# Sorting edges on chip in a two-layer graph network: the addresses of the scattered quads, and the order of TensorE's work around them

## The chip, the cores and the metric

One core of one Trainium2 chip runs the whole program. The metric is the device time of one execution in microseconds, lower is better. Engines are named as in the profile: PE is TensorE's matmuls, PEld its weight loads, DVE is VectorE, ACT ScalarE, POOL GpSimd, SP SyncE.

## The reference, cut to what matters

The model has a graph attention layer and two GraphSAGE convolutions over the same 200,000 edges of 12,500 nodes, each followed by a residual and a layer norm.

```python
edge_index = jnp.stack([src, dst])
x = _layernorm(x + _L0_gnn_ref(x, edge_index, ...), axis=-1)    # sums over edges grouped by src
x = _layernorm(x + _L1_gnn_ref(x, edge_index, ...), axis=-1)    # sums over edges grouped by tgt
```

The attention layer needs a maximum and sums over all edges with the same `src`, which come in no order (`dst` comes sorted). The kernel therefore first writes a list of the edges grouped by the 128-node block of their `src`: NB = 98 blocks. What is changed here lies wholly in the making of that list.

## The kernel before, in words

`window_sort` sorts the 200,000 edges by block. They lie on 125 partitions with 1,600 columns, and are taken in NW = 32 windows of 50 columns (6,250 edges). In each window an edge gets a slot in a small on-chip array, ordered by block, where each block begins at a multiple of four entries (a quad). The array has 128 partitions with 13 quads (WQUADS = 13, 52 columns), and is written to the list in memory by 13 indirect transfers, one for each column of quads. A transfer reads for each partition the address of its quad. That address is the quad's own place in the window plus an offset that depends on the quad's block: a step function of the quad's number, which steps up by `jump[b]` where block b's first quad is reached.

Each engine runs its own written-out order over the windows; semaphores tie them together. For window w (the lines are those of the kernel before):

- PE counts the edges of each block (`count`, L858, 50 small f16 matmuls), then sums the counts (`total`, L868).
- DVE `find_state` (L943 to L963) rounds the totals up to quads and scans them, which gives `first_quad` and, by a subtraction, `jump`. L959 compares all 13 x 98 pairs of quad number and first quad on 128 partitions (`reached`).
- DVE `find_address` multiplies `reached` by `jump` (L973), sums over the 98 blocks (L976) and adds the quad's own place (L980). The last step lets POOL go on (`state_out`), and lets PE overwrite the totals.
- ACT copies the first quads (L820), PE adds the bases of the columns (`add_bases`, L875), ACT and DVE split the bases in a high and a low part (L826, `base_low` L968). SP writes them to memory (L748) and, once they are there, brings them back as two extra partitions of `hot_block` (L751).
- DVE `hot_rows` (L935) makes the one-hot rows two windows ahead.
- PE `ranks` (L886): ten matmuls of 490 columns, five pairs, which wait for the returned bases (`bases_in`). DVE `slots_of` reduces each pair (L987).
- DVE `decode` (L994 to L1002) and `place_hots` (L1006, L1011, L1015) make the operands of placement; PE `place` (L896) puts the edges in their slots with 50 accumulating f16 matmuls. ACT (L832) and DVE `move_out` (L1024) take the result out of PSUM, and POOL scatters it (L784).

The orders that matter, from the `step` functions: on PE, step w is `add_bases(w+1)`, `place(w)`, `ranks(w+1)`, `count(w+2)`, `total(w+2)`. On DVE, step w is `slots_of(w)`, `decode(w)`, `move_out(w-1)`, `place_hots(w)`, `find_state(w+1)`, `find_address(w+1)`, `base_low(w+1)`, `hot_rows(w+2)`. On SP, each window has one transfer out and one back. POOL waits at each window for `moved_out`, `state_out` and for all scatters of the window before, then issues 13 scatters. Each engine's queue is in order, so a wait holds up all that stands behind it on that engine.

Of the kernel before, what the change touches and what calls it, by code (L numbers as in the profile page):

```python
# [24 lines left out]
P = 128  # L25
# [385 lines left out]
WCOLS = 50  # L411
# [6 lines left out]
TURN_W = 4  # L418
MARK = 16384.0
# [216 lines left out]
def window_sort(nc, k, s):  # L636
# [4 lines left out]
    with ExitStack() as c:  # L641
# [19 lines left out]
        quad_no = tmp("quad_no", [P, WQUADS, NB], F16)  # L661
# [12 lines left out]
        jump = tmp("jump", [P, NB])  # L674
        reached = tmp("reached", [P, WQUADS, NB], F16)
        jumps = tmp("jumps", [P, WQUADS, NB])
        moved_by = tmp("moved_by", [P, WQUADS])
# [35 lines left out]
        moved_out = sem("moved_out")  # L713
        scattered = k.kept("scattered_w")
# [3 lines left out]
        total_p = c.enter_context(nc.psum_tensor("total_w", [P, 512], F32))  # L718
        base_p = c.enter_context(nc.psum_tensor("base_w", [P, 512], F32))[:, 0:NB]
# [58 lines left out]
        def _(pool):  # L778
            pool.iota(quad_i[:, :], pattern=[[P, WQUADS]], base=0, channel_multiplier=1).then_inc(quads_set, 1)
            pool.wait_ge(k.pads_in[0], 16)  # L780
# [71 lines left out]
        def _(pe):  # L852
# [38 lines left out]
            def place(w, h):  # L891
                pe.wait_ge(hots, w + 1)
                if not (isinstance(w, int) and w == 0):
                    pe.wait_ge(moved_out, w)
                for j in range(WCOLS):
                    last = pe.matmul(place_p[:, 0:2 * WC].rearrange("p (a c) -> p a c", a=2), hot_part[:, h, :, j],  # L896
                                     valued[:, h, :, :, j], start=(j == 0), stop=(j == WCOLS - 1))
                last.then_inc(placed, 1)

            def step(w, j, i):  # L900
                h = j % 2
                if more(w, 1):
                    add_bases(w + 1, 1 - h)
                place(w, h)
                if more(w, 1):
                    ranks(w + 1, 1 - h)
                if more(w, 2):
                    count(w + 2, h)
                    total(w + 2, h)
# [5 lines left out]
            add_bases(0, 0)  # L915
            count(1, 1)
            total(1, 1)
            ranks(0, 0)
# [3 lines left out]
        def _(dve):  # L922
# [16 lines left out]
            def find_state(w, j):  # L939
# [13 lines left out]
                if not (isinstance(w, int) and w == 0):  # L953
# [5 lines left out]
                dve.tensor_tensor(reached[:, :, :], quad_no[:, :, :],  # L959
                                  first_quad[:, :].unsqueeze(1).to_broadcast([P, WQUADS, NB]), ALU.is_ge)  # L960
                dve.wait_ge(state, n + 6)
                dve.tensor_tensor(next_at[:, :], next_at[:, :], total_p[:, 0:NB], ALU.add)
                dve.tensor_tensor(jump[:, :], shift[:, 1:], shift[:, 0:NB], ALU.subtract).then_inc(state, 1)  # L963
                dve.wait_ge(state, n + 7)

# [1645 lines left out]
```

## Time and profile before

| what | us |
|---|---|
| median of 3 runs | 8164.72 (8164.65 to 8170.69) |
| the profiled execution: its time | 8167.22 |
| the profiled execution: span | 8165.6 |
| stretch with the set-up of the sort and its 32 windows | 182 to 1152 |
| attention layer | some 1400 to 3800 |
| the rest, convolutions and norms | 3800 to 8166 |

The profiled execution's time and its span differ by 1.6 us. Over the whole span PE is busy 72%, DVE 70%, ACT 31% and POOL 68%, but these shares are averages over stages with different limits: only the stretch of the sort bears on this change. A clock of 0.50 in the windows view is TensorE at 1.2 GHz, 1.00 is 2.4 GHz, and a value between them is a mean over a stretch with both.

### The profile page before, as it was taken

How to read it: one execution, taken by the hardware profiler on the slowest of the kernel's cores; microseconds unless marked ns; L12 is line 12 of the kernel's file. 1: busy time of each engine (PE TensorE's matmuls, PEld its weight loads, DVE VectorE, ACT ScalarE, POOL GpSimd, SP SyncE). 2: the span in 40 equal slices, each digit the busy share in tenths (PEclk: the TensorE clock that was granted, in tenths of full speed). 3: DMA queues.
4: the chain of work that ended last, by engine and by line, in shares of the span. 5: the costliest groups of instructions: out<-in, count | busy, mean ns of one | idle time of the engine just before them, and what ended most of it. 6: DMA issues, size and time to landing. Idle time of an engine off the chain costs nothing. (4 is left out here: it accounts for less than half of the span.)

```text
span 8165.6 us, 139866 instructions
## 1 busy us (share of the span) xinstructions
PE 5867.6 (72%) x26169; PEld 4077.9 (50%) x26170; DVE 5682.2 (70%) x18472; ACT 2503.0 (31%) x8996; POOL 5550.6 (68%) x5466
## 2 busy tenths in 40 slices
PE   5666637999999999997566666666675666666664
PEld 3344425666666666665444444444454444444443
DVE  4889965888888888888655555555555566666666
ACT  0000003888888888885100000000030000000002
POOL 0576754777777777773377777777727777777774
PEclk9555558999999999998887888788797888888886
DMA  0000005333333333335544444444464444444444
GB/s 17 3 3 2 2 20 152 100 99 99 99 99 99 99 99 98 99 99 174 172 118 118 118 119 118 118 119 119 117 204 120 118 120 117 117 120 118 120 118 137
DMA packets 438692, 837.89 MB, mean 103 GB/s; under 512 B 107532, under 2 KB 277648, under 8 KB 438549
## 3 DMA queue, kind: packets, MB, share of 16 engines
q0 software_dynamic: 253440, 658.48, 28.8%
q1 hardware_dynamic: 159585, 152.80, 6.0%
q10 hardware_dynamic: 25591, 25.74, 0.9%
q8 instruction: 30, 0.49, 0.0%
q14 instruction: 46, 0.38, 0.0%
HBM read 741.73 MB, written 94.90 MB: 102 GB/s over the span
## 5 line engine op out<-in xcount | busy, mean ns | idle before, releaser
L1475 POOL DMA_INDIRECT rows_s<-through,wanted_s x3136 | 2973.0, 948 | 992.5 <-issue 930.9
L1986 PE MATMUL part_s<-rows_s,onehot_s 128*128 x6656 | 2187.0, 486 | 1422.8 <-ACTq L1941 1279.7
L1986 PEld LDWEIGHTS part_s<-rows_s,onehot_s 128*128 128x128 f32 x6656 | 1521.0, 239 | 2011.9 <-issue 1755.7
L1475 POOL DMA_INDIRECT rows<-table,wanted x1760 | 1817.8, 1033 | 546.2 <-issue 512.4
L2017 DVE SCALAR_TENSOR_TENSOR acc<-part_s,share,acc 128x256 f32 x1664 | 805.3, 484 | 749.0 <-PE part_s L1986 697.4
L1945 ACT ACTIVATE wanted_s<-row 128x4 int32 x768 | 157.6, 205 | 3755.1 <-DMA rows_s<-through,wanted_s 3161.8
L2020 DVE TENSOR_TENSOR acc<-acc,part_s 128x257 f32 x1664 | 704.0, 423 | 849.8 <-PE part_s L1986 832.6
L1610 ACT ACTIVATE weighted<-rows,weighted 128x128 f32<-128x128 f32 x3520 | 1076.0, 389 | 14.2
L2004 DVE TENSOR_SCALAR onehot_s<-ramp,spot 128x128 f32<-128x128 f32 x3328 | 1042.5, 314 | 0.1
L1658 PE MATMUL part<-weighted,onehot_g 128*128 128x258 f32 x3520 | 1038.0, 423 | 0.0
L784 POOL DMA_INDIRECT list<-moved_w,address_w x416 | 631.0, 1517 | 339.3 <-DVE moved_w L1024 150.4
L1658 PEld LDWEIGHTS part<-weighted,onehot_g 128*128 128x128 f32 x3520 | 527.8, 189 | 349.4 <-ACT weighted L1610 179.5
L1758 DVE SCALAR_TENSOR_TENSOR acc<-acc,factor,part 128x129 f32 x1760 | 598.7, 343 | 7.6 <-PE part L1658 3.8
L1598 ACT ACTIVATE scores<-onehot_g,t_edge 128x128 f32<-128x128 f32 x1760 | 562.9, 390 | 45.5 <-DVE onehot_g L1703 17.4
L1648 PE MATMUL scores_t<-ident,scores 128*128 128x128 f32 x3520 | 548.6, 287 | 13.9
L1718 DVE TENSOR_REDUCE top<-scores_t 128x4 f32<-128x1024 f32 x440 | 535.8, 1218 | 0.4 <-PE scores_t L1648 0.4
L1648 PEld LDWEIGHTS scores_t<-ident,scores 128*128 128x128 f32 x3520 | 371.6, 141 | 187.8 <-DVE scores L1709 114.1
L1675 PEld LDWEIGHTS q_edge<-node,hot_node 128*128 128x128 f32 x3520 | 427.2, 192 | 71.1 <-issue 71.1
L1675 PE MATMUL q_edge<-node,hot_node 128*128 128x4 f32 x3520 | 452.0, 252 | 1.2 <-DVE power L1776 1.1
L1640 PE MATMUL hot_t<-ident,onehot_g 128*128 128x128 f32 x1760 | 280.2, 282 | 90.5 <-DVE onehot_g L1703 50.2
L896 PE MATMUL place_w<-valued_w,hot_part_w 125*128 125x104 f16 x1600 | 320.4, 377 | 10.2 <-DVE valued_w L1015 10.2
L1696 DVE TENSOR_TENSOR t_edge<-rows,t_low 128x8 f32<-128x8 f32 x440 | 73.5, 167 | 359.8 <-DMA rows<-table,wanted 359.7
(317 smaller groups left out, 6474.2 us busy)
## 6 DMA issues: line engine op xcount, KB each, us to landing
rows_s<-through,wanted_s POOLq DMA_INDIRECT x3136
rows<-table,wanted POOLq DMA_INDIRECT x1760
own<-table SPq DMA_DIRECT2D x14, 896.0 KB, 9.2
x<-total ACTq DMA_DIRECT2D x14, 896.0 KB, 8.4
through<-through_e ACTq DMA_DIRECT2D x14, 896.0 KB, 4.1
own_in_s<-x SPq DMA_DIRECT2D x98, 128.0 KB, 2.8
rest<-own_r_s SPq DMA_DIRECT2D x98, 128.0 KB
rest_m<-rest SPq DMA_DIRECT2D x14, 896.0 KB, 6.9
```

Of the source, the lines that this page charges most:

```text
L784: pool.indirect_dma_start(out=flat, out_offset=bass.IndirectOffsetOnAxis(ap=address[:, j, q:q + 1], axis=0), in_=moved[:, j % 2, q * QUAD: ...
L1475: pool.indirect_dma_start(out=k.rows[:, at, 0:width], out_offset=None, in_=table[:, :], in_offset=bass.IndirectOffsetOnAxis(ap=k.wanted[:, ...
L1598: last = act.activation(scores[:, 1, c, :], onehot[:, j % 4, c, :], ACT.Copy, scale=t_edge[:, j % 4, c, 1:2])
L1610: last = act.activation(weighted[:, j % 2, c, o:o + HD], k.rows[:, r * GROUP + c, h * HD:(h + 1) * HD], ACT.Copy, scale=weighted[:, j % 2, ...
L1648: last = pe.transpose(scores_t[:, h * GROUP + c, :], scores[:, h, c, :], k.ident[:, :])
L1658: mm = pe.matmul(part[:, (j % 2) * PAIRS + pair, 0:ACC], onehot[:, j % 4, c, :], weighted[:, j % 2, c, :], start=(of_pair == 0), stop=(of_ ...
L1675: mm = pe.matmul(q_edge[:, j % 2, c, :], hot_node[:, j % 2, c, :], node[:, j % 2, c // PAIR, :], start=True, stop=True)
L1758: dve.scalar_tensor_tensor(mine, mine, factor[:, j % 4, h, c:c + 1], part[:, (j % 2) * PAIRS + c, h * (HD + 1):(h + 1) * (HD + 1)], ALU.mu ...
L1986: pe.matmul(part[:, c, 0:WIDE], onehot[:, j % 4, c, :], k.rows[:, ds(at[c], 1), 0:WIDE], start=True, stop=True).then_inc(summed, 1)
L2004: ins = dve.tensor_scalar(onehot[:, j % 4, c, :], k.ramp[:, :], k.spot[:, ds(g * GROUP + c, 1)], None, ALU.is_equal)
L2017: dve.scalar_tensor_tensor(mine, part[:, c, 0:WIDE], k.share[:, ds(blocks[c], 1)], mine, ALU.mult, ALU.add).then_inc(added, 1)
L2020: dve.tensor_tensor(mine, mine, part[:, c, 0:WIDE], ALU.add).then_inc(added, 1)
```

## The change

The quads' offsets are no longer found by multiplying and reducing 13 x 98 elements on all 128 partitions. The first quad and the jump of block b are put on partition b (98 partitions) as two per-partition scalars, `first_of` and `jump_of`, by two products with an identity-like matrix whose rows are summed (`accum_out`). One instruction then writes `jumps`, 98 x 1664 in f32: for each of the 1,664 quads the jump of block b, if its first quad is reached, and zero otherwise. PE sums over the blocks (the partitions) with 13 f32 matmuls of 128 weight columns against one column of ones (`add_addresses`), into a free part of the PSUM bank of the totals. DVE adds the quad's own place from PSUM.

The orders change too. On PE, step w becomes the first ten columns of `place(w)`, `add_bases(w+1)`, the other 40 columns, `ranks(w+1)`, `add_addresses(w+1)`, `count(w+2)`, `total(w+2)`. On DVE `find_address(w)` moves from the end of step w-1 to step w, between `move_out(w-1)` and `place_hots(w)`. Before the loop, `ranks(0)` and `add_addresses(0)` come ahead of `count(1)`. The set-up has one more iota (98 x 1664) on POOL and another conversion on DVE.

```diff
--- before.py
+++ after.py
@@ -416,6 +416,7 @@
 SUBS = WCOLS // SUB
 BANK = 5
 TURN_W = 4
+EARLY = 10
 MARK = 16384.0
 PIECE_BITS = 11
 PIECE = 1 << PIECE_BITS
@@ -658,7 +659,8 @@
         earlier = tmp("earlier", [P, WCOLS], F16)
         ones_h = tmp("ones_h", [P, P], F16)
         quad_i = tmp("quad_i", [P, WQUADS], I32)
-        quad_no = tmp("quad_no", [P, WQUADS, NB], F16)
+        quad_row_i = tmp("quad_row_i", [NB, WQUADS * P], I32)
+        quad_row = tmp("quad_row", [NB, WQUADS * P])
         quad_at = tmp("quad_at", [P, WQUADS], F32)
         pad_bias = tmp("pad_bias", [P, 1])
         hot_block = tmp("hot_block", [P, 2, WCOLS, NB], F16)
@@ -671,10 +673,12 @@
         upto = tmp("upto", [P, NB])
         first_quad = tmp("first_quad", [P, NB], F16)
         shift = tmp("shift", [P, NB + 1])
-        jump = tmp("jump", [P, NB])
-        reached = tmp("reached", [P, WQUADS, NB], F16)
-        jumps = tmp("jumps", [P, WQUADS, NB])
-        moved_by = tmp("moved_by", [P, WQUADS])
+        step_of = tmp("step_of", [NB, NB + 1])
+        product = tmp("product", [NB, 2, NB + 1])
+        first_of = tmp("first_of", [NB, 1])
+        jump_of = tmp("jump_of", [NB, 1])
+        jumps = tmp("jumps", [NB, WQUADS * P])
+        ones_f = tmp("ones_f", [NB, 1])
         address = tmp("address", [P, TURN_W, WQUADS], I32)
         slot = tmp("slot", [EP, WCOLS])
         slot_i = tmp("slot_i", [EP, WCOLS], I32)
@@ -711,11 +715,14 @@
         placed = sem("placed")
         high_out = sem("high_out")
         moved_out = sem("moved_out")
+        jumped = sem("jumped")
+        addressed = sem("addressed")
         scattered = k.kept("scattered_w")
 
         rank = c.enter_context(nc.psum_tensor("rank_w", [P, 2, 2, 512], F32))
         count_p = c.enter_context(nc.psum_tensor("count_w", [P, 512], F32))
         total_p = c.enter_context(nc.psum_tensor("total_w", [P, 512], F32))
+        address_p = total_p[:, 256:256 + WQUADS]
         base_p = c.enter_context(nc.psum_tensor("base_w", [P, 512], F32))[:, 0:NB]
         place_p = c.enter_context(nc.psum_tensor("place_w", [P, 512], F32))
         block = c.enter_context(nc.Block())
@@ -777,6 +784,7 @@
         @block.gpsimd
         def _(pool):
             pool.iota(quad_i[:, :], pattern=[[P, WQUADS]], base=0, channel_multiplier=1).then_inc(quads_set, 1)
+            pool.iota(quad_row_i[:, :], pattern=[[1, WQUADS * P]], base=0, channel_multiplier=0).then_inc(quads_set, 1)
             pool.wait_ge(k.pads_in[0], 16)
 
             def spread(j):
@@ -888,22 +896,33 @@
                                          start=True, stop=True)
                     last.then_inc(ranked, 1)
 
-            def place(w, h):
-                pe.wait_ge(hots, w + 1)
-                if not (isinstance(w, int) and w == 0):
-                    pe.wait_ge(moved_out, w)
-                for j in range(WCOLS):
+            def add_addresses(w):
+                pe.wait_ge(jumped, w + 1)
+                for n in range(WQUADS):
+                    last = pe.matmul(address_p[:, n:n + 1], jumps[:, n * P:(n + 1) * P], ones_f[:, 0:1], start=True,
+                                     stop=True)
+                last.then_inc(addressed, 1)
+
+            def place(w, h, begin, end):
+                if begin == 0:
+                    pe.wait_ge(hots, w + 1)
+                    if not (isinstance(w, int) and w == 0):
+                        pe.wait_ge(moved_out, w)
+                for j in range(begin, end):
                     last = pe.matmul(place_p[:, 0:2 * WC].rearrange("p (a c) -> p a c", a=2), hot_part[:, h, :, j],
                                      valued[:, h, :, :, j], start=(j == 0), stop=(j == WCOLS - 1))
-                last.then_inc(placed, 1)
+                if end == WCOLS:
+                    last.then_inc(placed, 1)
 
             def step(w, j, i):
                 h = j % 2
+                place(w, h, 0, EARLY)
                 if more(w, 1):
                     add_bases(w + 1, 1 - h)
-                place(w, h)
+                place(w, h, EARLY, WCOLS)
                 if more(w, 1):
                     ranks(w + 1, 1 - h)
+                    add_addresses(w + 1)
                 if more(w, 2):
                     count(w + 2, h)
                     total(w + 2, h)
@@ -913,9 +932,10 @@
             count(0, 0)
             total(0, 0)
             add_bases(0, 0)
+            ranks(0, 0)
+            add_addresses(0)
             count(1, 1)
             total(1, 1)
-            ranks(0, 0)
             all_windows(pe, step)
 
         @block.vector
@@ -956,12 +976,15 @@
                 dve.wait_ge(state, n + 5)
                 dve.scalar_tensor_tensor(shift[:, 1:], first_quad[:, :], -float(QUAD), next_at[:, :], ALU.mult,
                                          ALU.add).then_inc(state, 1)
-                dve.tensor_tensor(reached[:, :, :], quad_no[:, :, :],
-                                  first_quad[:, :].unsqueeze(1).to_broadcast([P, WQUADS, NB]), ALU.is_ge)
+                dve.scalar_tensor_tensor(product[:, 0, 0:NB], first_quad[0:NB, :], 1.0, k.ident[0:NB, 0:NB], ALU.mult,
+                                         ALU.mult, accum_out=first_of[:, 0:1])
                 dve.wait_ge(state, n + 6)
+                dve.scalar_tensor_tensor(product[:, 1, :], shift[0:NB, :], 1.0, step_of[:, :], ALU.mult, ALU.mult,
+                                         accum_out=jump_of[:, 0:1]).then_inc(state, 1)
                 dve.tensor_tensor(next_at[:, :], next_at[:, :], total_p[:, 0:NB], ALU.add)
-                dve.tensor_tensor(jump[:, :], shift[:, 1:], shift[:, 0:NB], ALU.subtract).then_inc(state, 1)
                 dve.wait_ge(state, n + 7)
+                dve.tensor_scalar(jumps[:, :], quad_row[:, :], first_of[:, 0:1], jump_of[:, 0:1], ALU.is_ge,
+                                  ALU.mult).then_inc(jumped, 1)
 
             def base_low(w, h):
                 dve.wait_ge(bases_high, w + 1)
@@ -969,15 +992,10 @@
                                   ALU.subtract).then_inc(bases_out, 1)
 
             def find_address(w, j):
-                n = w * 2
-                dve.tensor_tensor(jumps[:, :, :], reached[:, :, :],
-                                  jump[:, :].unsqueeze(1).to_broadcast([P, WQUADS, NB]), ALU.mult).then_inc(jumped, 1)
-                dve.wait_ge(jumped, n + 1)
-                dve.tensor_reduce(moved_by[:, :], jumps[:, :, :], X, ALU.add).then_inc(jumped, 1)
-                dve.wait_ge(jumped, n + 2)
+                dve.wait_ge(addressed, w + 1)
                 if not (isinstance(w, int) and w < TURN_W):
                     dve.wait_ge(scattered, (w - TURN_W + 1) * (16 * WQUADS))
-                dve.tensor_tensor(address[:, j % TURN_W, :], moved_by[:, :], quad_at[:, :],
+                dve.tensor_tensor(address[:, j % TURN_W, :], address_p, quad_at[:, :],
                                   ALU.add).then_inc(state_out, 1)
 
             def slots_of(w, h):
@@ -1030,16 +1048,14 @@
                 decode(w)
                 if not (isinstance(w, int) and w == 0):
                     move_out(w - 1, 1 - h)
+                find_address(w, j)
                 place_hots(w, h)
                 if more(w, 1):
                     find_state(w + 1, j + 1)
-                if more(w, 1):
-                    find_address(w + 1, j + 1)
                     base_low(w + 1, 1 - h)
                 if more(w, 2):
                     hot_rows(w + 2, h)
 
-            jumped = sem("jumped")
             dve.tensor_copy(numbers[:, :, :], k.ramp[0:EP, :].unsqueeze(2).to_broadcast([EP, P, WCOLS]))
             dve.tensor_copy(key[:, :], s.key_block[:, 0, 0:EC])
             dve.memset(ones_h[:, :], 1.0)
@@ -1060,8 +1076,12 @@
             after_all(dve.tensor_copy(payload[:, 0, :], cut_i[:, :]))
             after_all(dve.tensor_single_scalar(cut_i[:, :], rest_i[:, :], PIECE - 1, ALU.bitwise_and))
             after_all(dve.tensor_copy(payload[:, 1, :], cut_i[:, :]))
-            dve.wait_ge(quads_set, 1)
-            dve.tensor_copy(quad_no[:, :, :], quad_i[:, :].unsqueeze(2).to_broadcast([P, WQUADS, NB]))
+            dve.memset(ones_f[:, :], 1.0)
+            after_all(dve.memset(step_of[:, 0:1], 0.0))
+            after_all(dve.tensor_copy(step_of[:, 1:], k.ident[0:NB, 0:NB]))
+            dve.tensor_tensor(step_of[:, 0:NB], step_of[:, 0:NB], k.ident[0:NB, 0:NB], ALU.subtract)
+            dve.wait_ge(quads_set, 2)
+            dve.tensor_copy(quad_row[:, :], quad_row_i[:, :])
             dve.tensor_scalar(quad_at[:, :], quad_i[:, :], float(QUAD), None, ALU.mult).then_inc(set_up, 1)
             dve.wait_ge(set_up, 1)
             hot_rows(0, 0)
@@ -1070,7 +1090,6 @@
             dve.tensor_copy(next_at[:, :], total_p[:, 0:NB]).then_inc(next_set, 1)
             dve.wait_ge(next_set, 1)
             find_state(0, 0)
-            find_address(0, 0)
             base_low(0, 0)
             all_windows(dve, step)
             move_out(NW - 1, (NW - 1) % 2)
```

## Rows read from the trace of the kernel before

**Rows 1.** Windows view, the sorting stage: us, busy us and count of PE, PEld, DVE, ACT, POOL, then clock, DMA share, GB/s.

```profile
182.00:1152.00 970.00, 608.03 (x3586) 394.15 (x3586) 833.47 (x983) 35.69 (x129) 630.96 (x416) 0.57 0.02 2
```

**Rows 2.** Lines L943 and L886 from 230 to 1160 us: minimum, median, maximum ns; first and last start.

```profile
L943 DVE TENSOR_SCALAR total_i_w<-total_w x31: 245/252/256, 230.6 to 1091.4; 128x98 int32<-128x98 f32 x31
...
L886 PE MATMUL rank_w<-hot_block_w,rank_of_w x310: 588/616/671, 242.5 to 1109.4; 127*125 127x490 f16 x155
...
  DMA hot_block_w<-bases: 29.1, 24
```

**Rows 3.** Timeline of one window: start us, us, engine, line, tiles, count, idle before and releaser.

```profile
612.30 0.25 DVE L943 TENSOR_SCALAR total_i_w<-total_w 128x98 int32<-128x98 f32 x1
...
614.13 0.82 DVE L959 TENSOR_TENSOR reached_w<-quad_no_w,first_quad_w 128x1274 f16<-128x1274 f16 x1
...
614.28 0.28 PE L875 MATMUL base_w<-counts_w,earlier_w 65*50 65x98 f16 x1 [7.77 <-ACT counts_w L820]
...
614.49 9.98 PE L896 MATMUL place_w<-valued_w,hot_part_w 125*128 125x104 f16 x50
...
615.31 1.49 DVE L973 TENSOR_TENSOR jumps_w<-reached_w,jump_w 128x1274 f32<-128x1274 f16 x1
...
616.84 1.48 DVE L976 TENSOR_REDUCE moved_by_w<-jumps_w 128x13 f32<-128x1274 f32 x1
...
618.44 0.24 DVE L968 TENSOR_TENSOR base_row_w<-base_w,base_row_w 50x98 f16<-50x98 f32 x1
...
618.72 0.29 SPq L748 DMA_DIRECT2D bases<-base_row_w  x1
...
624.54 1.89 PE L886 MATMUL rank_w<-hot_block_w,rank_of_w 127*125 127x490 f16 x4
...
625.65 5.87 DVE L987 TENSOR_REDUCE slot_w<-rank_w 125x10 f32<-125x980 f32 x5 [1.79 <-PE rank_w L886]
...
629.23 1.08 PE L886 MATMUL rank_w<-hot_block_w,rank_of_w 127*125 127x490 f16 x2 [0.18 <-DVE slot_w L987]
...
630.23 3.49 PE L858 MATMUL count_w<-hot_block_w,one_column_w 125*50 125x98 f16 x50
...
632.75 1.51 DVE L1006 TENSOR_TENSOR hot_col_w<-numbers_w,at_col_w 125x2600 f16<-125x2600 f16 x1
...
640.42 0.25 DVE L943 TENSOR_SCALAR total_i_w<-total_w 128x98 int32<-128x98 f32 x1
```

**Rows 4.** Timeline, the same transfers in an early window.

```profile
354.11 0.29 SPq L748 DMA_DIRECT2D bases<-base_row_w  x1
...
362.36 1.89 PE L886 MATMUL rank_w<-hot_block_w,rank_of_w 127*125 127x490 f16 x4 [2.36 <-DMA hot_block_w<-bases]
```

**Rows 5.** Timeline, f32 weight loads and matmuls elsewhere in the kernel.

```profile
168.75 0.47 PE L272 MATMUL sums<-edges_f,before_f 98*98 98x1 f32 x2
...
1183.63 2.63 PEld L537 LDWEIGHTS turned_items<-ident,rows_i 128*128 128x128 f32 x13 [17.79 <-DVE rows_i L602]
...
2000.66 0.97 PEld L1675 LDWEIGHTS q_edge<-node,hot_node 128*128 128x128 f32 x8 [0.16 <-issue]
```

**Rows 6.** Windows view of four short stretches, columns as in rows 1.

```profile
614.50:630.20 15.70, 14.99 (x61) 8.63 (x60) 13.73 (x12) 0.55 (x2) 12.84 (x8) 0.50 0.03 4
658.50:661.60 3.10, 3.08 (x51) 2.90 (x50) 2.79 (x10) 0.00 (x0) 0.00 (x0) 0.77 0.00 0
1183.60:1186.30 2.70, 2.67 (x13) 2.67 (x14) 2.67 (x2) 0.00 (x0) 2.09 (x3) 0.50 0.08 24
2000.00:2002.00 2.00, 2.00 (x16) 1.68 (x14) 1.25 (x9) 1.42 (x6) 1.39 (x3) 1.00 0.25 66
```

**Rows 7.** Line L380, a comparison and product with two per-partition operands.

```profile
L380 DVE TENSOR_SCALAR begun<-chunk_no,start x1: 1131/1131/1131, 169.9 to 169.9; 98x1760 bf16<-98x1760 int32 x1
```

**Rows 8.** Timeline of POOL, the first scatter of two successive windows.

```profile
780.02 1.72 POOL L784 DMA_INDIRECT list<-moved_w,address_w  x1 [4.52 <-DMA list<-moved_w,address_w]
...
806.76 1.46 POOL L784 DMA_INDIRECT list<-moved_w,address_w  x1 [4.54 <-DMA list<-moved_w,address_w]
```


## The prediction

> **What bounds the kernel now.** I start with the windows view. The sorting stretch lasts 970 us with DVE busy 86% of it, PE 63% and POOL 65% [rows 1]. None is full, so a chain through several engines sets the pace, and each of the 32 windows repeats it. By the first and last start of L943, 30 windows take 1091.4 - 230.6 = 860.8 us, 28.7 us each [rows 2]. One microsecond per window is thus some 31 us, 0.38% of the kernel. Below 0.2%, 16 us, a measurement of this kernel can hardly tell a difference from none.
>
> The timeline of one window gives the chain [rows 3]. I cut it at three moments.
> - S, the end of the last slot reduction: 625.65 + 5.87 = 631.52.
> - H, when DVE begins the next state (L943): 640.42, or one window earlier 612.30. The placement operands are ready with it.
> - R, when the rank matmuls begin: 624.54 after the H of 612.30.
>
> **S to H** is DVE's alone: 8.9 us, of which 1.2 are decoding and move-out (L1006 starts at 632.75), and 7.7 the placement operands. **H to R** is 12.2 us here. PE waits until 614.28 for the first quads, adds the bases, and places from 614.49 to 624.47. Beside it DVE computes addresses until 618.44 and only then lets SP send the bases to memory (618.72), from where they come back. The two paths end almost together: placement just wins here, with 5.8 us from the sending to the first rank matmul, while in an early window that takes from 354.11 to 362.36, 8.3 us [rows 4]. Ranks waited for it 24 times, 29.1 us in all [rows 2]. **R to S** is 7.0 us. The mean H to R is then 28.7 - 8.9 - 7.0 = 12.8.
>
> **What the change takes out of H to R.** Ten placement matmuls at 9.98/50 = 0.20 us start at H, plus 0.15 taken for the hand-over, where PE stood idle, and end at H + 2.15; the first quads are there at H + 1.98 (614.28). Then come add_bases with 0.25 and 40 x 0.20 = 8.0. Ranks begin some 0.1 before the last placement ends, as now: H + 10.3 instead of 12.2, a gain of 1.9.
>
> The exchange starts sooner too. DVE loses L959 (0.82, partly beside its neighbours), L973 (1.49) and L976 (1.48), with a semaphore after each [rows 3]. It gains two small products of 98 columns, taken as L943's 0.25 each plus 0.1 for reading out each sum, and the comparison of 1,664 columns. The nearest row is 1.13 us for 1,760 [rows 7], so 1.07. The comparison can start about H + 2.5 and end near H + 3.5, so SP sends the bases at H + 3.7, not 6.4. With an exchange of 5.8 to 8.3 us the ranks may start at H + 9.5 to 12.0. Where the exchange decides, the gain is 2.7; where placement decides, 1.9. The mean excess over the placement's end was 12.8 - 12.1 = 0.7, and shrinks to about 0.4. I take a new mean of 10.7, bounds 10.3 and 12.0: a gain of 2.1 us per window, 31 times, 65 us. The first exchange, before the loop, starts about 2.8 us sooner as well: 68 us gained in all.
>
> **What it puts into S to H.** Formerly the addresses were ready long before POOL asked. Now DVE waits for PE's sums between move-out and placement operands, and behind that wait stand the operands, the next state and the bases, all on the chain. PE can start the sums when the last rank matmuls are through, where counting starts today: 630.23, S - 1.3 [rows 3]. An f32 matmul is two weight loads and two matmuls in this trace: one call of L272 has two records. So 13 calls are 26 pairs. The matmul has one column, and the loads of 128 f32 columns set the pace. Where the clock is 0.50, 13 such loads took 2.63 us, 0.202 each; where it is 1.00, eight took 0.97, 0.121 each [rows 5, 6]. So the sums take 26 x 0.202 = 5.3 us or 26 x 0.121 = 3.15, and 0.3 more until DVE can read, since a single-column matmul lasts about that (0.47 for an overlapping pair [rows 5]).
>
> Which clock? From the first placement matmul to the last rank matmul, 16 us in which PE is recorded busy almost throughout, the mean is 0.50, so the clock is at 1.2 GHz up to S - 1.3, where the sums will stand. It rises while the counts run: 0.77 on average in 658.50 to 661.60 [rows 6]. What came ahead of a rise in this stage was always counting, which the change puts behind the sums. I take 1.2 GHz for all of them, as the row of the same stage's level says. The Trainium skill, "TensorE: Matmul & The Clock Gate", section "Part 1: The HAM clock gate", says that the default is the throttled clock and that sustained matmul activity releases it; by that rule, after 16 us of placement and ranks, the sums would run at 2.4 GHz and take 3.15 us. The trace disagrees: it shows 1.2 GHz at the end of such a stretch [rows 6].
>
> So the sums are readable at S - 1.3 + 5.3 + 0.3 = S + 4.3. DVE is there at S + 1.2 and waits 3.1. With 0.1 for the address itself and 7.7 for the operands, H comes at S + 12.1, 3.2 later than now, 32 times: 102 us lost. Bounds: 3.15 us of sums give S + 9.95, 1.05 later; loads at 0.24 (twice the fast figure) give S + 13.1, 4.2 later.
>
> **What is moved and costs nothing.** Counting and the totals shift behind the sums: with 4 us for counting at 1.2 GHz (3.49 here, with a rise in its middle [rows 3]) and 0.6 for copy and total they end near S + 4.0 + 4.0 + 0.6 = S + 8.6, and DVE reads the totals at S + 12.1, a cover of 3.5 us. The totals also wait for the addresses now (`state_out`), long done by then. If counting took 4 us more, the state would wait. POOL asks for the address of w after move-out of w, a whole window later; its queue sees no new wait. POOL's own pace where it lags behind is 806.76 - 780.02 = 26.7 us [rows 8], under the new period of 12.1 + 10.7 + 7.0 = 29.8, so it doesn't bind. SP issues the same transfers. In the set-up the larger iota runs on POOL beside DVE's conversions, and DVE's new conversion is about as long as the one removed: 0, with bounds of -1 and +3 us.
>
> **Sum.** -65 - 3 + 102 = +34 us on the profiled execution's own 8167.2: 8201. The median of the runs shown lies 2.5 below that execution, so 8198.
>
> **Rivals.**
> 1. *The sums run fast (not slower, in fact faster).* Place: between ranks and counts. Price: 3.15 us instead of 5.3 if the clock stands at 2.4 GHz at S - 1.3. Then 32 x 1.05 - 68 = -34 us: 8130. For it: 16 us of matmuls stand ahead of them, with PE recorded busy. The rule of the page named above asks for this one. Against it: the clock at the ranks' end [rows 6]. It turns the sign once the sums take less than about 4.2 us. Chance 0.10.
> 2. *The clock rises within the sums*, as it now does within the counts. A mean of 0.77 over 3.1 us is a rise 1.4 us into them; I bound it at 3. Then t us pass at 0.202 a pair and the remaining pairs take 0.121: 3.7 to 4.35 us in all, H at S + 10.5 to 11.1, so 1.6 to 2.2 us later than now, 32 times, less 68: -17 to +3, in the middle 8158. Against it: 16 us of placement and ranks end without a rise [rows 6]. Chance 0.15.
> 3. *The exchange takes the gain of placement.* If sending the bases 2.7 us sooner meets POOL's scatters and it lasts 8.3 us in every window, ranks begin at H + 12.0, and the gain is 0.8 x 31 + 3 = 28: +74 us, 8239. For it: rows 4, the early windows. Against it: both the sending and the scatters hang on DVE's chain, so their order stays as it is. Chance 0.12.
> 4. *The change doesn't do what it says:* the ten columns don't get ahead, because they still wait for something. Their only waits are `hots` and `moved_out`, both over at H. I give it no chance of its own; it would cost 1.9 x 31 = 59 us more than my forecast where placement decides.
>
> **How the numbers follow.** My forecast has 0.63, and its own range, from the bounds of 5.1 to 5.8 us of sums and 10.3 to 11.1 for H to R, is 8178 to 8228. The range for 8 in 10 leaves out rival 1 and the far end of rival 3: 8155 to 8236. Faster by over 0.2% is rival 1 and a little of rival 2: 0.13. Within 0.2% is most of rival 2 and the low edge of the forecast: 0.18. Slower: 0.69.
>
> **What the changed profile would show.** Right: `add_addresses` as 26 loads in 5.2 to 5.6 us after the last rank matmul; DVE's wait in front of the address addition, released by PE, near 3.1 us; a granted clock of 0.50 nearly throughout the stage, as the counts stand alone; first placement matmul 0.15 us after H; ranks at H + 10.3 to 11; L943's spacing 29.5 to 30. Wrong: sums at 0.12 us per load, or no wait on DVE; ranks still at H + 12, waiting for the returned bases; a spacing under 28.7; or a wait of the new state on the totals.

## The result, and the profile after

The changed kernel takes 8190.15 us (median of 8 runs, 8187.51 to 8196.01), the kernel before 8168.75 us in as many runs beside it. The ratio is 1.0028, with a 95% interval of 1.0017 to 1.0039: 21 us slower, where +33 was forecast. The profiled execution took 8192.5 us, 25 more than that of before. The stage of the sort in the windows view (columns as in rows 1), then two short stretches, the counts of one window and the sums ahead of them:

```profile
182.00:1180.00 998.00, 797.66 (x4418) 595.95 (x4418) 757.34 (x1019) 35.80 (x129) 647.33 (x417) 0.55 0.02 2
...
607.80:612.10 4.30, 4.26 (x51) 4.06 (x50) 4.21 (x3) 0.01 (x1) 3.69 (x3) 0.50 0.02 1
...
602.00:607.70 5.70, 5.70 (x28) 5.63 (x26) 2.73 (x9) 0.00 (x0) 1.57 (x2) 0.50 0.01 0
```

PE is busy 798 us in the stage, 190 more than before [rows 1], and DVE 76 less: the work went over as intended. The clock's mean is 0.55 instead of 0.57, and both the sums (602.00 to 607.70) and the counts behind them stand at 0.50, which is 1.2 GHz. Where counting followed the ranks directly it had been at 0.77 [rows 6], the highest of three windows in a row: the two before it give 0.59 (602.00 to 606.00) and 0.66 (630.20 to 633.80).

By line (minimum, median, maximum in ns, first and last start; then what the engine waited for, us and times; L963 is L943 of before, L894 is L886):

```profile
L963 DVE TENSOR_SCALAR total_i_w<-total_w x32: 246/253/259, 207.1 to 1111.0; 128x98 int32<-128x98 f32 x32
...
L894 PE MATMUL rank_w<-hot_block_w,rank_of_w x320: 588/615/670, 214.0 to 1127.0; 127*125 127x490 f16 x160
...
  DMA hot_block_w<-bases: 15.4, 10
...
L998 DVE TENSOR_TENSOR address_w<-total_w,quad_at_w x32: 170/172/174, 225.2 to 1133.0; 128x13 int32<-128x13 f32 x32
...
  PE total_w L902: 75.1, 26
  DMA list<-moved_w,address_w: 17.4, 6
```

L963 starts every (1111.0 - 207.1)/31 = 29.2 us. The ranks waited 15.4 us for the returned bases, ten times. Over the same 32 windows of the kernel before, under its L886, it was 34.8 us, 26 times:

```profile
  DMA hot_block_w<-bases: 34.8, 26
```

New is the wait ahead of the address addition (L998): 75.1 + 17.4 = 92.5 us over 32 windows, 2.9 us each. Six of these waits are put down to a scatter, the last event by the profile; they have the same length and place in the window as the others, so I count them as the same wait.

One window in the timeline (start, us, engine, line, count, idle before):

```profile
598.95 4.78 DVE L1005 TENSOR_REDUCE slot_w<-rank_w 125x10 f32<-125x980 f32 x4
...
601.90 5.86 PEld L902 LDWEIGHTS total_w<-ones_f_w,jumps_w 98*128 98x128 f32 x26 [0.18 <-issue]
...
607.89 0.17 DVE L998 TENSOR_TENSOR address_w<-total_w,quad_at_w 128x13 int32<-128x13 f32 x1 [2.84 <-PE total_w L902]
615.64 0.25 DVE L963 TENSOR_SCALAR total_i_w<-total_w 128x98 int32<-128x98 f32 x1
...
615.78 2.14 PE L912 MATMUL place_w<-valued_w,hot_part_w 125*128 125x104 f16 x10 [3.13 <-DVE valued_w L1033]
...
617.86 0.28 PE L883 MATMUL base_w<-counts_w,earlier_w 65*50 65x98 f16 x1
...
618.07 8.04 PE L912 MATMUL place_w<-valued_w,hot_part_w 125*128 125x104 f16 x40
...
619.38 0.29 SPq L755 DMA_DIRECT2D bases<-base_row_w  x1
...
623.09 0.22 SPq L758 DMA_DIRECT2D hot_block_w<-bases  x1
...
625.93 1.81 PE L894 MATMUL rank_w<-hot_block_w,rank_of_w 127*125 127x490 f16 x4
...
626.96 5.87 DVE L1005 TENSOR_REDUCE slot_w<-rank_w 125x10 f32<-125x980 f32 x5 [2.44 <-PE rank_w L894]
```

Read it with S, H and R as in the prediction. S is 603.73, where the last slot reduction ends. The sums' loads run from 601.90 to 607.76, DVE starts the address at 607.89, having waited 2.84 us, and the operands begin right behind it. H is 615.64, S + 11.9. The first ten placement columns start 0.14 later, the base matmul at 617.86 falls between them and the other 40, and placement ends at 626.11, H + 10.5. The bases leave at 619.38, H + 3.7. The ranks start at 625.93, H + 10.3, and have no wait for them in this window. In the kernel before, H was S + 8.9, the bases left at H + 6.4 and the ranks started at H + 12.2 [rows 3].

### The profile page after: what moved, and what is told of

The parts are those of the page before. It is cut to its first block and busy times, and to the rows that moved or that the text cites. A ratio compares the mean times of both kernels' runs of the same rounds, so it can differ in the third digit from the quotient of the medians.

```text
span 8190.9 us, 141525 instructions
## 1 busy us (share of the span) xinstructions
PE 6064.2 (74%) x27001; PEld 4278.3 (52%) x27002; DVE 5593.9 (68%) x18508; ACT 2504.3 (31%) x8996; POOL 5569.3 (68%) x5467
## 3 DMA queue, kind: packets, MB, share of 16 engines
q0 software_dynamic: 253440, 658.48, 28.9%
```

## The experiments

Each ratio is to the kernel before on the same chip, in the same set of runs. The kernel before had medians from 8169 to 8201 us in these sets, so ratios and the windows' lengths are compared, not times. The kernel before is itself part of that variation, so a difference of two ratios from two sets can be off by some microseconds. "Per window" is the mean distance of L943 or of the same line elsewhere.

**The ten columns alone.** Only PE's order is edited:

```diff
-                if more(w, 1):
-                    add_bases(w + 1, 1 - h)
-                place(w, h)
+                place(w, h, 0, EARLY)
+                if more(w, 1):
+                    add_bases(w + 1, 1 - h)
+                place(w, h, EARLY, WCOLS)
```

> The kernel before, with the placement alone split: ten columns ahead of the base matmul, addresses found as before. Theory (placement and the exchange of the bases are two paths, and the later one counts): placement ends at H + 10.4 instead of 12.2, but DVE still sends the bases at H + 6.4, and the exchange of 5 to 8 us lets the ranks begin only at 11.5 to 14.5, 12.5 in the mean instead of 12.8: 0 to 12 us faster than before. Rival (the ten columns are the whole gain and the exchange is hidden): ranks at H + 10.3, 1.9 x 31 = some 59 us faster than before.

Ratio 0.9995 (0.9986 to 1.0005): no difference. The rank matmuls over all windows, then one window of the timeline, show why:

```profile
L887 PE MATMUL rank_w<-hot_block_w,rank_of_w x320: 588/615/670, 216.0 to 1118.2; 127*125 127x490 f16 x160
...
  DMA hot_block_w<-bases: 110.2, 38
...
287.78 0.25 DVE L947 TENSOR_SCALAR total_i_w<-total_w 128x98 int32<-128x98 f32 x1
...
287.92 2.14 PE L898 MATMUL place_w<-valued_w,hot_part_w 125*128 125x104 f16 x10 [5.40 <-DVE valued_w L1019]
...
290.20 8.07 PE L898 MATMUL place_w<-valued_w,hot_part_w 125*128 125x104 f16 x40
...
294.19 0.29 SPq L749 DMA_DIRECT2D bases<-base_row_w  x1
...
300.38 0.22 SPq L752 DMA_DIRECT2D hot_block_w<-bases  x1
...
304.06 1.90 PE L887 MATMUL rank_w<-hot_block_w,rank_of_w 127*125 127x490 f16 x4 [5.79 <-DMA hot_block_w<-bases]
```

Placement ends at 298.27, H + 10.5, as meant. The bases leave at H + 6.4 as ever, go to SBUF only at 300.38, and the ranks begin at 304.06, after 5.79 us of idling PE. This window is one of the two with the longest wait, but over all windows it is the same: the wait for the bases is 110.2 us instead of 34.8, and the ranks begin at H + 13.1 in the mean, where the kernel before has 12.8 and I had expected 12.5. The ten columns bought a longer wait.

**The bases first, alone.** Two lines of DVE's step change places, and the same before the loop:

```diff
-                    find_address(w + 1, j + 1)
                     base_low(w + 1, 1 - h)
+                    find_address(w + 1, j + 1)
```

> The kernel before, with nothing changed but that the low part of the bases is taken, and so sent, ahead of the old address computation. The counterpart of the run with the ten columns alone. Theory (two paths, the later counts): the bases leave at H + 3.4 instead of 6.4, placement still ends at H + 12.2, so ranks begin at H + 12.1 in nearly all windows instead of 12.8 in the mean: 0.7 x 31 = 22 us faster than before, 15 to 30. Together with the 0 to 5 us of the ten columns alone that is less than the 46 us measured for both. Rival (the exchange lasts as much longer as it starts sooner, since it then meets more scatters): no faster than before.

Ratio 0.9952 (0.9938 to 0.9966), 39 us faster: more than I expected. The rank matmuls and the state's line, as above:

```profile
L886 PE MATMUL rank_w<-hot_block_w,rank_of_w x320: 370/615/670, 213.8 to 1081.6; 127*125 127x490 f16 x160
...
  DVE slot_w L987: 117.7, 160
...
L943 DVE TENSOR_SCALAR total_i_w<-total_w x32: 246/250/260, 207.1 to 1064.4; 128x98 int32<-128x98 f32 x32
```

No wait of the ranks for returned bases is left. The windows take (1064.4 - 207.1)/31 = 27.65 us, 0.9 less than the (1091.4 - 205.3)/31 = 28.6 of before, which is 29 us in all and leaves 10 unexplained. One profiled execution of each of the two kernels, on one chip, was to find them.

> The kernel before, for its trace on the same chip as the next one. The bases sent first gave 38 us where two thirds of that, 26, were in the two profiles of different chips. Theory (the exchange lasts longer on the chips that are slower for the kernel before, and the ranks wait for it there): if its time is near 8190 again, its windows take 29.0 us or more in the mean, with ranks 13.1 us or more after H. Rival (the rest of the kernel is slower there): windows 28.7 us.

> The kernel with the bases sent first, on the same chip as the one above. Theory: 27.85 us per window as in its first profile, since ranks wait for placement there and the exchange has 2 to 3 us of slack; the stage differs from that of the kernel before by the whole difference of the two times. Rival: the stage explains only 26 us of it.

The kernel before took 8178.1 us there, the other 8145.0. A second execution of the kernel before in the same set took 8184.8, so the difference of the two times is known to some 7 us only. Of the kernel before, then of the one with the bases first:

```profile
L943 DVE TENSOR_SCALAR total_i_w<-total_w x32: 248/253/260, 206.5 to 1101.9; 128x98 int32<-128x98 f32 x32
...
  DMA hot_block_w<-bases: 49.2, 28
```

```profile
L943 DVE TENSOR_SCALAR total_i_w<-total_w x32: 247/253/260, 206.6 to 1063.6; 128x98 int32<-128x98 f32 x32
```

Here the kernel before needs (1101.9 - 206.5)/31 = 28.9 us per window and waits 49.2 us for bases, where it was 34.8 in the first profile over the same 32 windows. With the bases first it is (1063.6 - 206.6)/31 = 27.65 us, the same to 0.01 on both chips (the text above, written before the run, gives 27.85 for the first profile; the rows give 27.65). The 38 us between the two last starts are a little more than the 33 between the two times. So the difference lies in the stage. Between the two profiles of the kernel before, only H to R differs (12.8 and 13.1 us in the mean; S to H is 8.9 and R to S 7.0 in both), so it is the exchange of the bases that makes its windows vary; with the bases sent first there is slack for it. Whether that is a matter of the chip or of the execution, and whether it explains the whole spread of 8169 to 8201 us, two executions don't show. I had expected a window of 29.0 or more and saw 28.9.

**Both, with the old addresses.** The two edits together, still no sums on TensorE.

> The kernel before, with the ten columns ahead and with the low part of the bases taken (and so sent) before the old address computation on DVE. No sums on TensorE. Theory (all that the change gains comes from the order, all that it loses from the wait for the sums): S to H stays 8.9, bases are sent at H + 3.4, placement ends at H + 10.4, DVE itself is busy until H + 11.5, so the chain would need 26.4 us per window; POOL, which needed 26.7 where it lagged, then sets the pace at 27 to 28: 20 to 55 us faster than before, likeliest 34. Rival A (POOL does not bind): 26.4 us, 71 us faster. Rival B (the sums' way of finding addresses brings the gain): no faster than before.

Ratio 0.9944 (0.9930 to 0.9957), 46 us faster. So the order alone brings more than the change's whole gain needs, without the new way of finding addresses. The two edits alone came to 4 and 39 us, 43 together. In the middle windows the pace is 26.3 us, less than either alone; in the late ones, from the twentieth on, it is 26.3 to 31.2, and DVE's move-out waits 30.0 us for scatters, nine times. More on that below.

**The sums without the ten columns.** The changed kernel, with `add_bases` ahead of all 50 columns again.

> The changed kernel with the base matmul ahead of all 50 placement columns again; the sums on TensorE stay. Theory: S to H stays 11.9, ranks wait for placement until H + 12.1, so the window is 31.0 us instead of 29.2 and the kernel 1.8 x 31 = 56 us slower than the changed one, 75 to 80 slower than before. Rival (sending the bases sooner was the whole gain): ranks stay near H + 10.3 and the time is that of the changed kernel, some 21 us slower than before.

Ratio 1.0072 (1.0059 to 1.0086): 59 us slower than before, and by the ratios some 36 to 43 slower than the changed kernel, where 56 was expected. One window:

```profile
606.08 0.25 DVE L962 TENSOR_SCALAR total_i_w<-total_w 128x98 int32<-128x98 f32 x1
...
608.35 10.04 PE L912 MATMUL place_w<-valued_w,hot_part_w 125*128 125x104 f16 x50
...
609.81 0.29 SPq L755 DMA_DIRECT2D bases<-base_row_w  x1
...
618.21 1.81 PE L894 MATMUL rank_w<-hot_block_w,rank_of_w 127*125 127x490 f16 x4
```

H is 606.08. The bases leave early, at H + 3.7, but placement starts 2.3 us after H and ends at 618.39, and the ranks begin at H + 12.1. The mechanism is the expected one in each window; by the state's line (207.6 to 1161.8) a window takes 30.8 us, 1.6 more than in the changed kernel's first profile and 1.4 more than in its second, 43 to 50 us in all: the changed kernel itself waits for bases in some windows, which my 1.8 left out. So the ten columns are worth nothing where the bases are late, and some 40 us where they are early. The dependence goes one way: the bases first have their 39 us without the ten columns.

**The changed kernel again**, as the level for the runs on other chips.

> The changed kernel itself, unedited, beside the kernel before on the same chip as the two below. Theory (in the profiles the stage grows by 18.6 us between the first and the last slot reduction): 10 to 32 us slower than before, a ratio of 1.001 to 1.004, as first measured. It gives the level from which the doubled sums and the kernel without the ten columns are read.

Ratio 1.0020 (1.0011 to 1.0029), as first measured within the intervals.

**Six of the 13 sums twice.**

```diff
-                    last = pe.matmul(address_p[:, n:n + 1], jumps[:, n * P:(n + 1) * P], ones_f[:, 0:1], start=True,
-                                     stop=True)
+                    for _ in range(2 if n < 6 else 1):
+                        last = pe.matmul(address_p[:, n:n + 1], jumps[:, n * P:(n + 1) * P], ones_f[:, 0:1],
+                                         start=True, stop=True)
```

> The changed kernel with six of the 13 sums done twice, the same values again: 12 more weight loads at 0.2135 us, 2.56 us per window. Theory (DVE's wait for the sums is on the chain in every window): 2.56 x 32 = 82 us slower than the changed kernel, and DVE waits 5.4 us instead of 2.84 ahead of the address addition. Rival (the wait has slack behind it, as POOL sets the pace of 28 to 29 us anyway): less than half of that, under 40 us slower.

Ratio 1.0104 (1.0088 to 1.0119), so by ratios 62 to 69 us over the changed kernel. The address addition:

```profile
L999 DVE TENSOR_TENSOR address_w<-total_w,quad_at_w x32: 170/172/173, 228.1 to 1213.0; 128x13 int32<-128x13 f32 x32
...
  PE total_w L903: 109.3, 20
  DMA list<-moved_w,address_w: 65.2, 12
```

DVE waits 109.3 + 65.2 = 174.5 us, 5.45 per window, 2.56 more than in the changed kernel, to the hundredth what 12 loads of 0.2135 come to. In time that is 82 us. The traces place nearly all of it in the stage: the last address addition starts at 1213.0, in the changed kernel's first profile at 1133.0 and in its second at 1140.6, so 80 or 72 us sooner. Part of what is missing is the exchange, waited for 13.6 us here and 15.4 and 21.8 there. The middles of the ratios fall short of 82 by 13 to 20, their intervals reach it (1.0119 less 1.0011 is 88 us); the changed kernel was not run beside this one, so the ratios stand less firmly than the rows. The wait is on the chain.

**The address addition behind the operands.** The sums keep their place on PE; DVE asks for them 7.7 us later. They move to the bank of the bases and the totals wait for `jumped`, since otherwise the totals would be held up instead.

```diff
-        address_p = total_p[:, 256:256 + WQUADS]
+        address_p = base_bank[:, 256:256 + WQUADS]
...
-                    pe.wait_ge(state_out, w)
+                    pe.wait_ge(jumped, w)
...
-                find_address(w, j)
                 place_hots(w, h)
+                find_address(w, j)
```

> The changed kernel with DVE's address addition moved behind the placement operands, where the sums have long been ready; the sums go to the PSUM bank of the bases, and the totals wait for the jumps instead of the addresses, so that nothing else is held up. Theory (the loss is the wait, not the sums): S to H falls from 11.9 to 9.0, ranks stay at H + 10.4, the chain asks for 26.4 us and POOL for 27 to 28: 20 to 55 us faster than before, 40 to 75 faster than the changed kernel. The totals end about S + 9.0, just when DVE reads them, and may cost 0.1 to 0.4 of that. Rival (TensorE is the bound with its 5.5 us more work per window): the time stays within 10 us of the changed kernel.

Ratio 0.9928 (0.9914 to 0.9941): 8142.6 against 8200.6 us, 58 us faster than before and 75 to 82 faster than the changed kernel by the ratios, a little more than the 20 to 55 and 40 to 75 expected. TensorE does the same extra work in it, so it was the wait that cost. But the pace does not last. DVE's move-out late in the stage, with idle time and its releaser:

```profile
912.42 0.21 DVE L1043 TENSOR_TENSOR moved_w<-high_part_w,place_w 128x52 int32<-128x52 f32 x1 [1.57 <-DMA list<-moved_w,address_w]
...
940.87 0.21 DVE L1043 TENSOR_TENSOR moved_w<-high_part_w,place_w 128x52 int32<-128x52 f32 x1 [2.44 <-DMA list<-moved_w,address_w]
...
969.11 0.21 DVE L1043 TENSOR_TENSOR moved_w<-high_part_w,place_w 128x52 int32<-128x52 f32 x1 [1.39 <-DMA list<-moved_w,address_w]
```

It now waits for scatters, at a distance of (969.11 - 912.42)/2 = 28.3 us. POOL in the same kernel:

```profile
L793 POOL DMA_INDIRECT list<-moved_w,address_w x416: 952/959/5749, 249.9 to 1111.6; - x139
...
  DVE moved_w L1043: 98.0, 10
  DMA list<-moved_w,address_w: 86.9, 22
```

POOL waits for move-out in ten windows and for the landing of its own last scatters in 22, and DVE, two windows ahead, finds the buffer of moved entries still in use. The lag doesn't grow evenly. One of POOL's rows, in the ninth window:

```profile
487.22 1.76 POOL L793 DMA_INDIRECT list<-moved_w,address_w  x1 [5.47 <-issue]
```

Between two scatters POOL otherwise idles 0.30 us. Here it stands still for 5.47, and the trace shows nothing that it waited for; it does so again at 718.1 for 3.7 us and at 971.6 for 7.0, each time after another 113 scatters. Its lag behind move-out goes from 3.0 to 12.0 us over the first stop and from 14.9 to 21.7 over the second, and some windows later DVE begins to wait for it. Every trace of this case has these three stops, 3.6 to 7.0 us long, after 113, 226 and 339 scatters. What they are is open.

**Eleven scatters for thirteen.** In the same kernel POOL leaves out the last two columns of quads of each window (`SPREAD = WQUADS - 2`, in the loop and in the counts that others wait for), so that part of the list keeps its padding.

> The kernel with the address addition behind the operands, and POOL scatters 11 of the 13 columns of quads in each window: the last two columns of each window are left out of the list, which keeps its padding there. Theory (with the wait gone, POOL is the bound: its lag behind move-out grows to two windows, then DVE waits for it): POOL needs 2.5 us less per window, lags less, the window stays at 26.1 us to the end, and the kernel is 30 to 60 us faster than with 13 scatters, a ratio of 0.985 to 0.989 to the kernel before. Rival (POOL's lag is harmless and the late windows are slow for another reason): under 10 us faster, the late windows still 27 to 31 us.

Ratio 0.9887 (0.9872 to 0.9902), 34 us below the kernel with 13. Move-out, then the state's line:

```profile
L1044 DVE TENSOR_TENSOR moved_w<-high_part_w,place_w x32: 207/208/210, 248.2 to 1058.1; 128x52 int32<-128x52 f32 x32
...
  ACT high_part_w L842: 10.3, 1
```

```profile
L965 DVE TENSOR_SCALAR total_i_w<-total_w x32: 246/248/261, 207.4 to 1018.9; 128x98 int32<-128x98 f32 x32
```

No wait of move-out for scatters is left, and POOL waits for move-out again, 24 times and 179.0 us. The windows take (1018.9 - 207.4)/31 = 26.2 us to the end, and the last scatter begins at 1077.0 instead of 1111.6: 35 us, as much as the ratios say. The attention layer finds fewer edges and takes other data, so a few microseconds of the rest of the kernel are not comparable. POOL is the next bound. (Eleven scatters also move the stops to later windows, so this run doesn't tell the stops from the plain cost of two more scatters.)

**The counts ahead of the sums.** The kernel with the address addition behind the operands, and all 13 scatters, with PE's order ranks, counts, sums, totals.

> As the kernel before this one in the list, and the counts run ahead of the sums on TensorE, then the totals. Theory on the clock (in this stage it rose only while counts ran straight behind ranks): the clock rises within the counts, and the 26 loads of the sums behind them take part of their way at 0.11 us: 3.0 to 4.5 us instead of 5.86. The sums are ready before DVE asks, so the time is within 6 us of the other. Rival (the clock falls or stays low through the sums): 5.5 to 5.9 us for the 26 loads.

Ratio 0.9928 (0.9914 to 0.9942), the same as without it. The weight loads of counts and sums, then the windows view of ranks, counts and sums:

```profile
617.34 4.08 PEld L867 LDWEIGHTS count_w<-hot_block_w,one_column_w 125*50 125x50 f16 x50 [0.72 <-issue]
621.55 3.08 PEld L903 LDWEIGHTS base_w<-ones_f_w,jumps_w 98*128 98x128 f32 x26
```

```profile
611.50:617.30 5.80, 5.16 (x13) 1.72 (x10) 4.46 (x4) 0.30 (x1) 4.58 (x5) 0.50 0.03 2
617.30:621.50 4.20, 4.20 (x51) 4.08 (x50) 3.89 (x11) 0.00 (x0) 3.28 (x4) 0.50 0.02 2
621.50:624.70 3.20, 3.20 (x29) 3.13 (x27) 3.20 (x2) 0.25 (x1) 2.90 (x2) 0.96 0.01 1
```

The 26 loads take 3.08 us instead of 5.86, 0.118 each. The ranks and the counts stand at 0.50, the sums at 0.96. In the 30 windows that have counts ahead of the sums they take 2.98 to 3.77 us; in the first and the last window, which have none, 5.86. What ran straight ahead of the rise was counting, again. By the clock records of the kernel before, each of the 31 rises between 200 and 1090 us begins while counts run, and in the changed kernel 15 of 22 do and the other seven come within 1 us behind them; none begins in placement or ranks ahead of the counts. What it is in the counts that brings the rise, no run separates. DVE in the same window:

```profile
601.50 0.25 DVE L966 TENSOR_SCALAR total_i_w<-total_w 128x98 int32<-128x98 f32 x1
...
627.62 0.26 DVE L966 TENSOR_SCALAR total_i_w<-total_w 128x98 int32<-128x98 f32 x1
```

From 601.50 to 627.62 the window takes 26.1 us, and the sums had been read by then without a wait.

## Why the prediction was right, point by point

- **The three moments.** S to H: 12.1 forecast, 11.9 measured. H to R: 10.7 forecast; 10.3 in the window shown, and 29.2 - 11.9 - 6.9 = 10.4 in the mean. R to S: 7.0, measured 6.9. One reading was off without effect: the ranks begin "some 0.1 before the last placement ends, as now", but in the rows of before they begin at 624.54, 0.07 behind its end (614.49 + 9.98). In the changed kernel they begin 0.18 before it (625.93 and 626.11).
- **The sums at 1.2 GHz.** Forecast 5.3 us plus 0.3 until DVE can read, so a wait of 3.1. Measured 5.86 us, begun 0.5 us sooner than the counts had been (601.90 is S - 1.8, where 1.3 was forecast): the first load starts 0.6 us before the last rank matmul ends, the counts' first load had started 0.1 before. The price of 0.202 for a load was the mean of 13, 2.63/13; within that row the first two start 0.06 us apart and the others 0.213, which is also the distance of the sums' loads. So the loads were sized too low and their start too late, and the two errors offset by luck: 2.84 us of wait, 3.1 forecast.
- **The clock.** The sums ran at 0.50 in 602.00 to 607.70, and their loads took 5.86 or 5.87 us in each of the 32 windows. Behind counts they ran at 0.96. The fast rival was wrong for this place; its 3.15 us is the right figure behind the counts (3.08), and there it no longer matters, since nobody waits. By the Trainium skill, "TensorE: Matmul & The Clock Gate", section "Part 1: The HAM clock gate", sustained matmul activity releases the throttled clock; the trace differs for 16 us of placement and ranks, at 0.50 to their end, and the measurement decides.
- **Two paths between H and R.** The bases left at H + 3.7, as forecast. The ten columns alone gave nothing, the bases alone 39 us with ranks at H + 12.0, and both are needed for H + 10.3.
- **The term that was off** is the gain of H to R: 2.1 us per window forecast, 12.8 - 10.4 = 2.4 measured, 75 us over 31 windows instead of 65. The exchange was waited for in ten windows only, less than the mean of 10.7 stood for. The wait's term was 3.2 x 32 = 102 against 3.0 x 32 = 97. The first ranks came 9.6 us behind their H before (205.3 and 214.9) and 6.9 now (207.1 and 214.0), 2.7 sooner, where 2.8 was forecast. The first H itself is 1.8 us later, but that is no cost of the set-up that could be shown: a second profile of the kernel before has it at 206.5, and the one with the bases first, whose set-up is unchanged, at 207.1. With these the sum is 97 - 75 - 3 + 2 = +21, and the rows agree: the last move-out begins 20.8 us later (1151.3, formerly 1130.5). The two profiled executions differ by 25. The last scatter begins 18.2 us later than before (1151.0 and 1169.2), as POOL's lag at the end is shorter, the first gather of the attention layer 20.3 us later, and 5 us more come together behind it. What makes those is open; they are within what the other runs' executions differ by.
- **POOL** did not bind in the changed kernel, as forecast; it does as soon as the wait is gone. My floor of 26.7 us came from one distance between two windows in which POOL lagged, and was low: in the late windows shown its pace was 28.3, and it left out the three stops.
- **The changed profile's other marks** came true in part. The totals were never late (L963 waited for them once, before the loop). The spacing of 29.2 lay just under the 29.5 to 30 named. The clock was 0.50 through sums and counts of the window shown, but 0.55 over the stage and not nearly 0.50 throughout: in 22 windows it still rises, late in the counts or just behind them, where nothing on the chain runs on PE.

What the change does, then, is to pay 97 us for one wait and to earn 78 (75 in the loop, 3 ahead of it) by an order that doesn't need the sums. Swapping two lines of the kernel before earns 39 us with no new work; the changed kernel with its address addition 7.7 us further down the queue earns 58.

## What to carry to other kernels

Before work is handed to another engine, look at where the result is asked for: the same 26 weight loads cost 97 us behind a wait in the middle of the chain and nothing behind work that was due anyway. When two paths join, shortening the one that doesn't end last gives nothing; an edit that measures zero alone can be worth 40 us with its partner. And when a chain gets shorter, work out the floor of each other engine over many windows, stops included, not from its best one.

## What the runs showed of the hardware that was not expected

- A single-column f32 matmul of 128 weight columns costs its two weight loads: 5.86 us for 26 at a granted clock of 0.50, 1.2 GHz (0.225 each, the hand-over included), 3.08 us for 26 where it was 0.96, so at 2.4 GHz nearly throughout (0.118 each).
- The round trip of 19 KB of bases through memory is what made the windows of the kernel before vary: they took 28.6 and 28.9 us in two profiles on two chips, and 27.65 on two chips where the bases were sent first. From the first issue to the second it was 3.7 us in the changed kernel's window above and 6.2 in the window of the ten columns alone.
- A scatter whose issue takes POOL 0.96 us takes 5.75 where DVE's comparison of 5.24 us runs beside it (619.61, L955 from 619.28, in the changed kernel), and 3.10 beside one of 3.48 (610.62, L1029 from 609.39). A window holds one of each, so POOL's floor depends on what DVE does at the time.
- POOL stands still between two scatters for 3.6 to 7.0 us after each 113th, in all 13 traces, whatever else the kernel does there.
